# Slot norms and gammas taken off the slot embeddings and applied at four later places, in a decoder layer with a soft mixture of experts

## The chip, the cores and the metric

One Trainium2 chip, eight cores. Each core runs the whole layer for one of the eight sequences; nothing is exchanged. The time is the device time of the slowest core in microseconds, and lower is better.

## The reference

Per sequence, x has 256 tokens of 256 features. First self-attention with relative positions and then cross-attention on 120 context tokens, 16 heads each, are added to x. The change touches the third part, a soft mixture of experts on x after a layer norm:

```python
n = jnp.linalg.norm(x, axis=-1, keepdims=True)
rmsnorm: x / jnp.maximum(n, 1e-12) * SCALE * gamma        # SCALE = 16
xn = rmsnorm(x, norm_gamma)
sn = rmsnorm(slot_embeds, slot_norm_gamma)                # 8 experts x 128 slots x 256
logits = jnp.einsum('bnd,esd->bnes', xn, sn)
dispatch = jax.nn.softmax(logits, axis=1)                 # over the tokens
combine = jax.nn.softmax(logits.reshape(b, n, e * s), axis=-1)   # over all slots
slots = jnp.einsum('bnd,bnes->besd', xn, dispatch)
h = gelu(slots @ w1 + b1);  eo = h @ w2 + b2              # per expert
out = jnp.einsum('bmd,bnm->bnd', eo, combine)
```

So each slot embedding needs the inverse of its own norm (one number per slot) and gamma times 16 (one number per feature) before it is multiplied with the tokens.

## The kernel before

The order of the work is written out by hand for each engine: five instruction streams, tied by semaphores. Nothing is scheduled automatically, so an instruction runs when all before it on its engine have been issued and its semaphores are there.

**Self-attention** runs in 16 steps g (one step: 16 query positions in two score tiles of 128 x 256). Per step TensorE computes the scores (lines 110 to 112 and 1074) and transposes the probabilities of step g-2 (line 1098); VectorE takes the row maxima (753), inverts the sums (760) and copies the transposed probabilities out of PSUM (771); ScalarE takes the exponentials (516); GpSimd normalises (371). Cross-attention follows in eight steps (16 to 23) of the same kind.

**The slots** are prepared in gaps of these steps. ScalarE squares and sums them in steps 3 to 6 (581) and multiplies both gammas by 16 in step 7 (572, 573); GpSimd takes the roots (420). In step 8 VectorE clamps and inverts the norms (`scale_slots`, 821 to 823) and then scales the embeddings in place, one instruction of 128 x 256 per expert (827): experts 0 and 1 in step 8, 2 and 3 in step 9, 4 to 7 in step 10. TensorE's `transpose_slots(j)` (1153, steps 9 to 12) waits for two scaled experts, and from j = 2 on for the low part of the pair two before, whose PSUM bank it takes over. A pair j of experts, transposed, fills one bank: two chunks c of 128 features, with 256 slots each. ScalarE copies it out rounded (`slot_t.hi`, line 585) and VectorE subtracts that from the bank to get the rest (`split_slots`, 832). High and low parts are multiplied separately later on.

**The routing stage** starts once the tokens of the third norm are transposed. For each pair j TensorE computes the column logits (`col_logits`, 1276 to 1281): slots on the partitions, two experts of 256 tokens each in a bank. VectorE takes the negated maximum over the tokens (`col_maximum`, 907), ScalarE the exponentials with that as bias (`col_exponentials`, 614), and a copy of the logits (`copy_logits`, 619), from which the row softmax is made later. VectorE normalises the columns (911, 914), TensorE transposes them (1290), ScalarE rounds them (`disp_hi`, 626), VectorE takes the rest (`disp_lo`, 921), and TensorE forms the expert inputs (`fill_slots`, 110 to 112), which ScalarE copies out (630). Behind `split_dispatch(3)` VectorE's queue has two roundings of second expert weights (936) and the two row maxima (925); behind these stand ScalarE's row exponentials (634), the load of the Gelu table, the first hidden layers (668, 673) and the rounding of the transposed combine weights (662), of which VectorE takes the rest (931). TensorE's first `outputs(0)` (lines 110 to 112 again) waits for the hidden layer and for these combine weights.

**The experts** follow one after the other on TensorE up to the end.

A number that belongs to a slot is read by an instruction as a pointer operand: `bias=col_max[:, j, s:s + 1]` is one number per partition out of SBUF.

## Time and profile before

| | |
|---|---|
| median of 3 runs | 182.85 us (182.64 to 182.92) |
| the profiled execution: its own time | 181.07 us |
| its span, on the slowest core (core 1) | 179.3 us (all cores: 176.8 to 179.3) |
| TensorE busy | 168.2 us, 94% of the span |
| its weight loads | 138.7 us, 77% |
| ScalarE busy | 105.5 us, 59% |
| VectorE busy | 104.7 us, 58% |
| GpSimd busy | 88.9 us, 50% |
| mean granted clock of TensorE, core 1 | 0.990 of full speed |
| chain that ended last | TensorE 62%, VectorE 16%, ScalarE 10%, issue 4%, DMA 3% |

All times in what follows are of this one profiled execution, in us from the start of its span on core 1. The span is the time from the first to the last instruction; the execution's own time has the launch around it and is 1.8 us longer. Instructions of one engine may overlap a little in the records: one begins about 0.1 us before the end of its forerunner where it waits for nothing. "Issue" stands for an engine's waiting for nothing that the profile knows. PE is TensorE, PEld its weight loads, DVE VectorE, ACT ScalarE, POOL GpSimd. The records show each product of full float32 matrices as two.

### The profile page before, as it was taken

The page shows a single profiled execution, that of the slowest core. Times are in us where ns is not written, and L with a number is a line of the kernel's source. Part 1 is how long each engine was busy: PE and PEld are TensorE (multiplying, and loading weights), DVE is VectorE, ACT ScalarE, POOL GpSimd, SP SyncE. Part 2 cuts the span into 40 slices and gives each one's busy share as a digit, 9 for nine tenths or more (in the row PEclk, how much of TensorE's full clock was granted, in tenths as well). Part 3 has the DMA queues.
Part 4 walks back from the last instruction along what each step waited for, and adds up shares of the span by engine and source line. Part 5 has one row for each costly group of instructions (what it writes and reads, how often), then busy time and mean ns, then how long its engine had stood idle before and what let it go on. Part 6 is the DMA issues. An engine that isn't in the chain of part 4 may idle for free.

```text
span 179.3 us, 3724 instructions; the slowest of 8 cores (176.8 to 179.3 us)
## 1 busy us (share of the span) xinstructions
PE 168.2 (94%) x1420; PEld 138.7 (77%) x1420; DVE 104.7 (58%) x228; ACT 105.5 (59%) x320; POOL 88.9 (50%) x79
## 2 busy tenths in 40 slices
PE   7869999999999999899799999997999999999993
PEld 7657666666676657564558999996999999999992
DVE  3395564737996874689855396905733424335253
ACT  2144747885343345778631398299896696787700
POOL 5184256356693744474713100794075664854900
PEclk9999999999999999999879999999999999999999
DMA  5999999300000000599998000000069999000001
GB/s 86 272 297 302 347 288 309 121 0 0 0 4 0 0 4 0 199 290 263 285 304 285 24 4 0 0 4 0 0 194 316 292 303 276 32 0 4 0 0 59
DMA packets 13841, 23.14 MB, mean 129 GB/s; under 512 B 768, under 2 KB 10752, under 8 KB 13696
## 3 DMA queue, kind: packets, MB, share of 16 engines
q1 hardware_dynamic: 13824, 22.91, 42.0%
q8 instruction: 11, 0.18, 0.4%
q14 instruction: 6, 0.05, 0.1%
HBM read 22.64 MB, written 0.26 MB: 128 GB/s over the span
## 4 chain that ended last, share of the span: by engine, by line
PE 62%; DVE 16%; ACT 10%; issue 4%; DMA 3%; POOL 2%; DVEq 1%; SPq 1%
PE banks L1342 12%; PE banks L110 9%; PE banks L1074 8%; PE banks L111 7%; PE banks L112 7%; DVE slot_emb L827 4%; PE banks L1098 3%; DMA rel_raw<-in_rel_window 3%; ACT prob L516 3%; DVE q_masked L718 2%; PE banks L1143 2%; DVE neg_max L753 2%; PE banks L1125 1%; PE banks L1077 1%; PE banks L1037 1%
## 5 line engine op out<-in xcount | busy, mean ns | idle before, releaser
L516 ACT ACTIVATE prob<-banks,neg_max 128x256 f32<-128x256 f32 (+1 forms) x64 | 26.0, 421 | 23.1 <-DVE neg_max L753 23.1
L371 POOL TENSOR_TENSOR prob<-prob,rsum 128x512 f32<-128x512 f32 (+2 forms) x24 | 24.8, 1035 | 26.4 <-DVE rsum L760 23.7
L942 DVE TENSOR_TENSOR hid_lo<-banks,hid_hi 128x512 fp32r<-128x512 f32 x16 | 11.1, 692 | 30.3 <-ACT hid_hi L673 30.2
L463 POOL TENSOR_TENSOR w_split_lo<-early_w,w_split_hi 128x2048 fp32r<-128x2048 f32 x4 | 19.1, 4792 | 17.5 <-DVE w_split_hi L936 12.6
L753 DVE TENSOR_REDUCE neg_max<-banks 128x2 f32<-128x512 f32 (+1 forms) x24 | 16.2, 673 | 17.1 <-PE banks L1074 15.2
L463 POOL TENSOR_TENSOR w_split_lo<-late_w,w_split_hi 128x2048 fp32r<-128x2048 f32 x4 | 18.4, 4591 | 15.0 <-ACT w_split_hi L678 15.0
L1074 PE MATMUL banks<-kt,q_by_head 128*64 128x256 f32 x128 | 20.9, 404 | 0.0
L110 PE MATMUL banks<-w_split_hi,hid_hi 128*128 128x256 f32 x64 | 18.7, 292 | 1.6 <-issue 1.6
L668 ACT ACTIVATE banks<-banks,lasting 128x128 f32<-128x128 f32 x64 | 17.8, 344 | 2.8 <-PE banks L1342 2.5
L112 PE MATMUL banks<-w_split_lo,hid_hi 128*128 128x256 f32 x64 | 18.1, 283 | 0.0
L111 PE MATMUL banks<-w_split_hi,hid_lo 128*128 128x256 f32 x64 | 18.1, 283 | 0.0
L1342 PE MATMUL banks<-inp,early_w 128*128 128x128 f32 x128 | 14.9, 275 | 0.0
L1342 PE MATMUL banks<-inp,late_w 128*128 128x128 f32 x128 | 14.9, 275 | 0.0
L1342 PEld LDWEIGHTS banks<-inp,late_w 128*128 128x128 f32 x128 | 14.6, 192 | 0.0
L1342 PEld LDWEIGHTS banks<-inp,early_w 128*128 128x128 f32 x128 | 14.6, 192 | 0.0
L771 DVE COPY prob_t<-banks 128x512 f32<-128x512 f32 (+1 forms) x21 | 14.1, 673 | 0.4 <-PE banks L1098 0.4
L110 PEld LDWEIGHTS banks<-w_split_hi,hid_hi 128*128 128x128 f32 x64 | 12.3, 192 | 1.8 <-issue 1.8
L516 ACT ACTIVATION_READ_ACCUMULATOR prob<-banks,neg_max 128x1 f32 x64 | 13.3, 208 | 0.0
L110 PE MATMUL banks<-rel_hi,q_by_pos_hi 128*128 128x256 f32 x32 | 12.2, 382 | 0.1
L111 PEld LDWEIGHTS banks<-w_split_hi,hid_lo 128*128 128x128 f32 x64 | 12.3, 192 | 0.0
L112 PEld LDWEIGHTS banks<-w_split_lo,hid_hi 128*128 128x128 f32 x64 | 12.2, 191 | 0.0
L110 PEld LDWEIGHTS banks<-rel_hi,q_by_pos_hi 128*128 128x128 f32 x32 | 6.0, 188 | 6.7 <-issue 6.4
(160 smaller groups left out, 392.0 us busy)
## 6 DMA issues: line engine op xcount, KB each, us to landing
early_w<-in_w SPq DMA_DIRECT2D x8, 1024.0 KB, 12.7
late_w<-in_w SPq DMA_DIRECT2D x8, 1024.0 KB, 14.2
slot_emb<-in_slot_embeds SPq DMA_DIRECT2D x1, 1024.0 KB, 14.5
b<-in_b SPq DMA_DIRECT2D x1, 1024.0 KB, 4.6
cross_kv<-in_cross_kv SPq DMA_DIRECT2D x1, 641.0 KB, 9.4
cross_q<-in_cross_q SPq DMA_DIRECT2D x1, 641.0 KB, 11.3
queries<-in_queries SPq DMA_DIRECT2D x1, 384.0 KB, 4.9
values<-in_values SPq DMA_DIRECT2D x1, 384.0 KB, 7.1
```

The costliest lines, as they stand in the source:

```text
L110: nc.tensor.matmul(out, a.hi, b.hi, start=start, stop=False)
L111: nc.tensor.matmul(out, a.lo, b.hi, start=False, stop=False)
L112: return nc.tensor.matmul(out, a.hi, b.lo, start=False, stop=stop)
L371: nc.gpsimd.tensor_tensor(rows, rows, along(rsum[:, g % ROWS, own], "p (s a) -> p s a", (P, own.stop - own.start, size), a=1), ALU.mult).t ...
L463: nc.gpsimd.tensor_tensor(part.lo[:], w2_of(e), part[:].hi_value(), ALU.subtract).then_inc(w2_lo, 1)
L516: m = nc.scalar.activation(prob[:, r, s * size:(s + 1) * size], score_bank(g)[:, s * size:(s + 1) * size], ACT.Exp, bias=neg_max[:, r, s:s ...
L668: m = nc.scalar.activation(hidden[:, k, :], hidden[:, k, :], ACT.Gelu, bias=b1[:, e, n * HK // 2 + k:n * HK // 2 + k + 1])
L753: nc.vector.tensor_reduce(neg_max[:, g % ROWS, :groups], score_bank(g)[:, :groups * size].rearrange("p (s j) -> p s j", s=groups), AX.X, A ...
L771: nc.vector.tensor_copy(to, transposed).then_inc(pt_ready, 1)
L942: nc.vector.tensor_tensor(part.lo, hidden_bank(e, n), part.hi_value(), ALU.subtract).then_inc(h_lo, 1)
L1074: m = nc.tensor.matmul(bank[g % RING][rows, to], q_by_head[:, c, n].rearrange("p h i -> p (h i)"), kt[:, c, :], start=False, stop=True)
L1342: m = nc.tensor.matmul(bank[4 + (2 * e + n) % 4][:, k % 4 * P:(k % 4 + 1) * P], w1_of(e)[:, c, k * P:(k + 1) * P], inp[:, c, e * SLOTS:(e ...
```

## The change

The slot embeddings are no longer scaled in place; `transpose_slots` transposes them as they were loaded and waits for their load alone. In the place of `scale_slots` stands `invert_slots` in step 10: the clamp and the reciprocal. After the transposition a feature has a partition of its own, so gamma is one number per partition of chunk c; it is loaded as two columns in place of 256 (`lasting` shrinks from 288 to 161 KB) and applied where the bank is read: by ScalarE as the scale of two copies of 256 columns, by VectorE in a `scalar_tensor_tensor` that multiplies the bank by gamma and subtracts the high part.

The inverse norm comes in later. The column logits lack it; a slot is a partition there, so it is one number per partition of each half of a bank. It is positive, so the maximum of the raw logits times the inverse norm is the maximum: `col_maximum` writes `raw_max`, waits for it, and multiplies two columns by `slot_inv` into `col_max`. The exponentials get it as their scale beside the bias, and the logits are copied with it as scale, in two halves.

```diff
-    "lasting": (("gamma", D), ("slot_gamma", D), ("b1", E * HK)),
+    "lasting": (("gamma", D), ("slot_gamma", C), ("b1", E * HK)),
...
                     act.wait_ge(slot_psum, j + 1)
-                    nc.scalar.copy(slot_t.hi[:, :, j * 2 * SLOTS:(j + 1) * 2 * SLOTS],
-                                   bank[6 + j % 2].rearrange("p (c n) -> p c n", c=C)).then_inc(slot_hi, 1)
+                    if j == 0:
+                        act.wait_ge(gamma_scaled, 2)
+                    for c in range(C):
+                        m = nc.scalar.activation(slot_t.hi[:, c, j * 2 * SLOTS:(j + 1) * 2 * SLOTS], slot_bank(j)[:, c * 2 * SLOTS:(c + 1) * 2 * SLOTS],
+                                                 ACT.Copy, scale=slot_gamma[:, c:c + 1])
+                    m.then_inc(slot_hi, 1)
...
             def col_exponentials(j):
                 act.wait_ge(col_max_ready, j + 1)
+                if j == 0:
+                    act.wait_ge(slot_inverse, 1)
...
                     m = nc.scalar.activation(col_prob[:, j % RING, s, :], bank[j][:, s * S:(s + 1) * S], ACT.Exp,
-                                             bias=col_max[:, j, s:s + 1], accum_out=col_sum[:, j, s:s + 1])
+                                             bias=col_max[:, j, s:s + 1], scale=slot_inv[:, 2 * j + s:2 * j + s + 1], accum_out=col_sum[:, j, s:s + 1])
...
             def copy_logits(j):
-                nc.scalar.copy(log[:, j, :], bank[j]).then_inc(log_ready, 1)
+                for s in range(2):
+                    m = nc.scalar.activation(log[:, j, s * S:(s + 1) * S], bank[j][:, s * S:(s + 1) * S], ACT.Copy, scale=slot_inv[:, 2 * j + s:2 * j + s + 1])
+                m.then_inc(log_ready, 1)
...
-            def scale_slots(j):
-                if j == 0:
-                    dve.wait_ge(slot_root, 2)
-                    nc.vector.tensor_scalar(slot_clamped[:], slot_norm[:], 1e-12, None, ALU.max)
-                    dve.drain()
-                    nc.vector.reciprocal(slot_inv[:], slot_clamped[:])
-                    dve.drain()
-                    dve.wait_ge(gamma_scaled, 2)
-                for e in (2 * j, 2 * j + 1):
-                    nc.vector.scalar_tensor_tensor(slot_emb[:, e, :], slot_emb[:, e, :], slot_inv[:, e:e + 1], slot_gamma, ALU.mult, ALU.mult).then_inc(slot_scaled, 1)
+            def invert_slots():
+                dve.wait_ge(slot_root, 2)
+                nc.vector.tensor_scalar(slot_clamped[:], slot_norm[:], 1e-12, None, ALU.max)
+                dve.drain()
+                nc.vector.reciprocal(slot_inv[:], slot_clamped[:]).then_inc(slot_inverse, 1)
...
-                nc.vector.tensor_tensor(part.lo, bank[6 + j % 2].rearrange("p (c n) -> p c n", c=C), part.hi_value(), ALU.subtract).then_inc(slot_lo, 1)
+                for c in range(C):
+                    part = slot_t[:, c, j * 2 * SLOTS:(j + 1) * 2 * SLOTS]
+                    m = nc.vector.scalar_tensor_tensor(part.lo, slot_bank(j)[:, c * 2 * SLOTS:(c + 1) * 2 * SLOTS], slot_gamma[:, c:c + 1], part.hi_value(),
+                                                       ALU.mult, ALU.subtract)
+                m.then_inc(slot_lo, 1)
...
-                for j in {8: (0,), 9: (1,), 10: (2, 3)}.get(g, ()):
-                    scale_slots(j)
+                if g == 10:
+                    invert_slots()
...
-                nc.vector.tensor_reduce(col_max[:, j, :], bank[j].rearrange("p (s n) -> p s n", s=2), AX.X, ALU.max, negate=True).then_inc(col_max_ready, 1)
+                nc.vector.tensor_reduce(raw_max[:, j, :], bank[j].rearrange("p (s n) -> p s n", s=2), AX.X, ALU.max, negate=True).then_inc(raw_max_ready, 1)
+                dve.wait_ge(raw_max_ready, j + 1)
+                nc.vector.tensor_tensor(col_max[:, j, :], raw_max[:, j, :], slot_inv[:, 2 * j:2 * j + 2], ALU.mult).then_inc(col_max_ready, 1)
...
             def transpose_slots(j):
-                pe.wait_ge(slot_scaled, 2 * j + 2)
+                if j == 0:
+                    pe.wait_ge(slots_in, DMA)
```

Three places show how the instructions stand. VectorE in attention steps 8 to 10, before (753 the maximum, 760 the inverse sums, 771 the probability copy):

```order
L823 RECIPROCAL slot_inv<-slot_clamped 128x8
L827 SCALAR_TENSOR_TENSOR slot_emb<-slot_emb,slot_inv,lasting 128x256 x2
L771 COPY prob_t<-banks 128x32x16
L753 TENSOR_REDUCE neg_max<-banks 128x2
L760 RECIPROCAL rsum<-sums 128x2
L827 SCALAR_TENSOR_TENSOR slot_emb<-slot_emb,slot_inv,lasting 128x256 x2
L771 COPY prob_t<-banks 128x32x16
L753 TENSOR_REDUCE neg_max<-banks 128x2
L760 RECIPROCAL rsum<-sums 128x2
L827 SCALAR_TENSOR_TENSOR slot_emb<-slot_emb,slot_inv,lasting 128x256 x4
L771 COPY prob_t<-banks 128x32x16
L832 TENSOR_TENSOR slot_t_lo<-banks,slot_t_hi 128x2x256
```

and VectorE in steps 10 and 11 of the change (765, 772 and 783 are now these three lines):

```order
L765 TENSOR_REDUCE neg_max<-banks 128x2
L772 RECIPROCAL rsum<-sums 128x2
L832 TENSOR_SCALAR slot_clamped<-slot_norm 128x8
L834 RECIPROCAL slot_inv<-slot_clamped 128x8
L783 COPY prob_t<-banks 128x32x16
L840 SCALAR_TENSOR_TENSOR slot_t_lo<-banks,lasting,slot_t_hi 128x256 x2
L765 TENSOR_REDUCE neg_max<-banks 128x2
L772 RECIPROCAL rsum<-sums 128x2
L783 COPY prob_t<-banks 128x32x16
L840 SCALAR_TENSOR_TENSOR slot_t_lo<-banks,lasting,slot_t_hi 128x256 x2
```

The eight scalings are gone, the clamp has moved from step 8 to step 10, and each subtraction has become two.

ScalarE in the routing stage, before:

```order
L614 ACTIVATE col_prob,col_sum<-banks,col_max 128x256 x2
L619 COPY log<-banks 128x512
L614 ACTIVATE col_prob,col_sum<-banks,col_max 128x256 x2
L619 COPY log<-banks 128x512
L626 CAST disp_hi<-banks 128x512
L614 ACTIVATE col_prob,col_sum<-banks,col_max 128x256 x2
L626 CAST disp_hi<-banks 128x512
L614 ACTIVATE col_prob,col_sum<-banks,col_max 128x256 x2
L630 COPY inp<-banks 128x2x256
L626 CAST disp_hi<-banks 128x512
L619 COPY log<-banks 128x512 x2
```

and in the change:

```order
L624 ACTIVATE col_prob,col_sum<-banks,col_max,slot_inv 128x256 x2
L630 ACTIVATE log<-banks,slot_inv 128x256 x2
L624 ACTIVATE col_prob,col_sum<-banks,col_max,slot_inv 128x256 x2
L630 ACTIVATE log<-banks,slot_inv 128x256 x2
L638 CAST disp_hi<-banks 128x512
L624 ACTIVATE col_prob,col_sum<-banks,col_max,slot_inv 128x256 x2
L638 CAST disp_hi<-banks 128x512
L624 ACTIVATE col_prob,col_sum<-banks,col_max,slot_inv 128x256 x2
L642 COPY inp<-banks 128x2x256
L638 CAST disp_hi<-banks 128x512
L630 ACTIVATE log<-banks,slot_inv 128x256 x4
```

The order is the same; the exponentials have one operand more, and four copies of 512 columns are eight of 256. Behind these rows stand, in both, one more copy of expert inputs and the last rounding.

VectorE at the start of that stage, in the change:

```order
L917 TENSOR_REDUCE raw_max<-banks 128x2
L919 TENSOR_TENSOR col_max<-raw_max,slot_inv 128x2
L917 TENSOR_REDUCE raw_max<-banks 128x2
L919 TENSOR_TENSOR col_max<-raw_max,slot_inv 128x2
L923 RECIPROCAL col_inv<-col_sum 128x2
L926 TENSOR_SCALAR col_prob<-col_prob,col_inv 128x256 x2
```

Each maximum has its multiplication right behind it; before, the rows with `slot_inv` were not there.

## Rows read from the trace of the kernel before

**Rows 1.** Busy time by stretch: engines (instructions), granted clock, DMA share, GB/s.
```profile
43.10:55.00 11.90, 11.73 (x133) 7.85 (x132) 11.67 (x21) 4.47 (x16) 7.95 (x10) 1.00 0.01 1
```

**Rows 2.** Groups by shape, VectorE: busy us, mean ns, idle time before.
```profile
L827 DVE SCALAR_TENSOR_TENSOR slot_emb<-slot_emb,slot_inv,lasting 128x256 f32<-128x256 f32 x8 | 6.9, 907 | 0.1
```

**Rows 3.** Chain of waits, 50 to 55 us: start, us, what.
```profile
50.30 3.32 DVE slot_emb L827 x4
...
54.97 0.63 PE banks L1153 x4
```

**Rows 4.** Timeline of TensorE in slot steps: start, us, instruction, idle before.
```profile
45.70 0.66 PE L1098 MATMUL banks<-consts,prob 128*128 128x128 f32 x4
...
46.73 0.36 PE L110 MATMUL banks<-rel_hi,q_by_pos_hi 128*128 128x256 f32 x1
...
54.14 0.66 PE L1098 MATMUL banks<-consts,prob 128*128 128x128 f32 x4
54.97 0.63 PE L1153 MATMUL banks<-consts,slot_emb 128*128 128x128 f32 x4 [0.17 <-DVE slot_t_lo L832]
...
58.46 0.66 PE L1098 MATMUL banks<-consts,prob 128*128 128x128 f32 x4
58.95 0.60 PE L1153 MATMUL banks<-consts,slot_emb 128*128 128x128 f32 x4
59.31 0.36 PE L110 MATMUL banks<-rel_hi,q_by_pos_hi 128*128 128x256 f32 x1
```

**Rows 5.** Timeline of the weight loads, at the first context products.
```profile
49.99 1.69 PEld L1125 LDWEIGHTS banks<-prob_t,vz 128*32 128x32 f32 x64 [0.17 <-issue]
```

**Rows 6.** Timeline of VectorE, the last maximum of the self-attention.
```profile
67.19 0.69 DVE L753 TENSOR_REDUCE neg_max<-banks 128x2 f32<-128x512 f32 x1 [1.15 <-PE banks L1074]
```

**Rows 7.** Groups by shape, VectorE: prices of two forms.
```profile
L987 DVE SCALAR_TENSOR_TENSOR result<-banks,comb_inv,x_res 128x256 f32<-128x256 f32 x2 | 0.9, 480 | 0.7 <-PE banks L112 0.7
...
L821 DVE TENSOR_SCALAR slot_clamped<-slot_norm 128x8 f32<-128x8 f32 x1 | 0.2, 151 | 0.0
```

**Rows 8.** Timeline of VectorE, an instruction and one that waits for it.
```profile
129.18 0.42 DVE L950 TENSOR_TENSOR banks<-banks,b 128x256 f32<-128x256 f32 x1
129.63 0.42 DVE L952 CAST outs_hi<-banks 128x256 fp32r<-128x256 f32 x1
```

**Rows 9.** Groups by shape, ScalarE: prices.
```profile
L488 ACT ACTIVATE q_by_head<-qt,consts 128x256 f32<-128x256 f32 x8 | 4.0, 511 | 0.0
L614 ACT ACTIVATE col_prob<-banks,col_max 128x256 f32<-128x256 f32 x8 | 3.7, 473 | 2.2 <-DVE col_max L907 2.2
...
L619 ACT COPY log<-banks 128x512 f32<-128x512 f32 x4 | 2.3, 598 | 0.0
...
L549 ACT CAST xt_hi<-banks 128x256 fp32r<-128x256 f32 x2 | 0.7, 372 | 4.2 <-PE banks L1002 4.2
```

**Rows 10.** Timeline of ScalarE, two instructions with a bias operand, merged.
```profile
14.89 0.84 ACT L498 ACTIVATE kt<-banks,bks 128x256 f32<-128x256 f32 x2 [0.28 <-PE banks L1023]
```

**Rows 11.** Timeline of ScalarE in the routing stage.
```profile
102.06 0.47 ACT L614 ACTIVATE col_prob<-banks,col_max 128x256 f32<-128x256 f32 x1 [2.22 <-DVE col_max L907]
...
104.42 0.58 ACT L619 COPY log<-banks 128x512 f32<-128x512 f32 x1
104.99 0.59 ACT L626 CAST disp_hi<-banks 128x512 fp32r<-128x512 f32 x1
...
106.86 0.59 ACT L626 CAST disp_hi<-banks 128x512 fp32r<-128x512 f32 x1 [0.36 <-PE banks L1290]
```

**Rows 12.** Chain of waits at the end of the routing stage.
```profile
110.75 0.60 ACT disp_hi L626
...
111.98 2.35 DVE w_split_hi L936 x2
```

**Rows 13.** Timeline of TensorE, the first expert output.
```profile
125.78 0.36 PE L110 MATMUL banks<-w_split_hi,hid_hi 128*128 128x256 f32 x1 [1.61 <-issue]
```

**Rows 14.** Busy time by stretch, as rows 1, in the cross-attention.
```profile
88.00:90.00 2.00, 1.80 (x5) 1.33 (x6) 1.08 (x4) 0.68 (x2) 0.89 (x2) 0.58 1.03 232
```

More of the change, by code:

```diff
@@ L217, in decoder_layer @@
     xt3 = third.halves("xt3", [P, C, S])
-    col_max, col_sum, col_inv = (third.sb(n, [P, EP, 2]) for n in ("col_max", "col_sum", "col_inv"))
+    raw_max, col_max, col_sum, col_inv = (third.sb(n, [P, EP, 2]) for n in ("raw_max", "col_max", "col_sum", "col_inv"))
     row_max, comb_sum, comb_inv = (third.sb(n, [P, T]) for n in ("row_max", "comb_sum", "comb_inv"))
@@ L243, in decoder_layer @@
     k2_psum, k2_ready, v2_psum, v2_ready = sems("k2_psum k2_ready v2_psum v2_ready")
-    slot_sq, slot_root, slot_scaled, slot_psum, slot_hi, slot_lo, gamma_scaled = sems("slot_sq slot_root slot_scaled slot_psum slot_hi slot_lo gamma_scaled")
+    slot_sq, slot_root, slot_inverse, raw_max_ready, slot_psum, slot_hi, slot_lo, gamma_scaled = sems("slot_sq slot_root slot_inverse raw_max_ready slot_psum slot_hi slot_lo gamma_scaled")
     s_psum, max_ready, exp_neg_ready, one_ready, exp_ready, rsum_ready, norm_ready, norm_ready_act, pt_psum, pt_ready, pt_ready_act = sems(
@@ L296, in context_bank, with slot_bank @@
         return bank[c if (layer, t) == (1, T - 1) else 4].rearrange("p (c n) -> p c n", c=C)
+    def slot_bank(j):
+        return bank[6 + j % 2]
     def hidden_bank(e, n):
@@ L816, in split_xt3 @@
                 nc.vector.tensor_tensor(xt3.lo[:, :, cols], bank[6 + t][:, :D].rearrange("p (c n) -> p c n", c=C), xt3[:, :, cols].hi_value(), ALU.subtract).then_inc(xt3_lo, 1)
-            def scale_slots(j):
-                if j == 0:
-                    dve.wait_ge(slot_root, 2)
-                    nc.vector.tensor_scalar(slot_clamped[:], slot_norm[:], 1e-12, None, ALU.max)
-                    dve.drain()
-                    nc.vector.reciprocal(slot_inv[:], slot_clamped[:])
-                    dve.drain()
-                    dve.wait_ge(gamma_scaled, 2)
-                for e in (2 * j, 2 * j + 1):
-                    nc.vector.scalar_tensor_tensor(slot_emb[:, e, :], slot_emb[:, e, :], slot_inv[:, e:e + 1], slot_gamma, ALU.mult, ALU.mult).then_inc(slot_scaled, 1)
+            def invert_slots():
[3 more added lines that the diff above has]
+                nc.vector.reciprocal(slot_inv[:], slot_clamped[:]).then_inc(slot_inverse, 1)
             def split_slots(j):
-                part = slot_t[:, :, j * 2 * SLOTS:(j + 1) * 2 * SLOTS]
                 dve.wait_ge(slot_hi, j + 1)
-                nc.vector.tensor_tensor(part.lo, bank[6 + j % 2].rearrange("p (c n) -> p c n", c=C), part.hi_value(), ALU.subtract).then_inc(slot_lo, 1)
+                for c in range(C):
[3 more added lines that the diff above has]
+                m.then_inc(slot_lo, 1)
             for g in range(PAIRS):
@@ L1152, in transpose_slots @@
                     for e in range(2):
-                        m = nc.tensor.transpose(bank[6 + j % 2][:, (c * 2 + e) * P:(c * 2 + e + 1) * P], slot_emb[:, 2 * j + e, c * P:(c + 1) * P], ident)
+                        m = nc.tensor.transpose(slot_bank(j)[:, (c * 2 + e) * P:(c * 2 + e + 1) * P], slot_emb[:, 2 * j + e, c * P:(c + 1) * P], ident)
                 m.then_inc(slot_psum, 1)
@@ L1408, in lay_out @@
         "xbq": columns(get["L0_xattn_bq"]), "xbk": columns(get["L0_xattn_bk"]), "xbv": every_row(get["L0_xattn_bv"]), "xbp": every_row(get["L0_xattn_bp"]),
-        "gamma": every_row(get["L0_ffn_norm_gamma"]), "slot_gamma": every_row(get["L0_ffn_slot_norm_gamma"]),
+        "gamma": every_row(get["L0_ffn_norm_gamma"]), "slot_gamma": columns(get["L0_ffn_slot_norm_gamma"]),
         "b1": get["L0_ffn_b1"].reshape(E, HK, P).transpose(2, 0, 1).reshape(P, E * HK),
```

## The prediction, made before any run of the change

> **What bounds the kernel now.** Four views, in this order. First the busy time by stretch: from 43.1 to 55 us, the three steps of attention in which the slots are scaled, TensorE is busy 11.73 us of 11.9 and VectorE 11.67 [rows 1], so the table alone does not say which of the two holds the stretch. Then the chain of waits: it runs over VectorE there, through the eight scalings at line 827 (0.907 us each, 6.9 in all [rows 2]), and hands over to TensorE only at 54.97, when the third slot transpose gets its bank [rows 3]. A reader who stops here would book a gain of six microseconds. Third, the starts of TensorE's instructions, which show how late it really was: that is the table from which the first term comes [rows 4]. Fourth, the routing stage (101 to 112 us): ScalarE works there with next to no pause, and what it ends with, the rounding of the last dispatch tile at 110.75, releases VectorE's subtraction, the two weight roundings at 111.98 that are queued behind it, and all that follows up to the first expert output on TensorE at 125.78 [rows 11 to 13]. From there TensorE alone holds the end.
>
> **Part 1: the scaling goes.** VectorE loses 6.9 us of line 827. What TensorE gets of it is read from its starts. Undisturbed, a probability transpose is followed by the slot transpose 0.49 us later and by the next scores 0.85 us later (58.46, 58.95, 59.31 [rows 4]). In the step of the first slot pair the scores came 1.03 us behind the transpose (45.70, 46.73): 0.18 lost. In the step of the third pair the slot transpose came 0.83 behind (54.14, 54.97): 0.34 lost. Elsewhere in the stretch I find the natural spacing. VectorE was late, but TensorE had its own work to do meanwhile. Gain: **-0.52 us**. Ends: -0.34 if only the last wait is one the change removes, -0.75 if some quarter of a microsecond more hides in gaps that I take for natural.
>
> What covers the rest of this part: the hi copy becomes two scaled copies per pair on ScalarE (about 0.25 us more, four times; price below), but ScalarE was busy only 4.47 of the 11.9 us [rows 1]. The lo part becomes two scalar_tensor_tensor of 256 columns; with 0.48 each for that form out of PSUM [rows 7] a pair steps on by about 0.76 where the one subtraction took 0.60, so VectorE gets back 0.16 four times. The last maximum of the self-attention, behind all four, waits 1.15 us for TensorE [rows 6]: absorbed. Moved next to them, the clamp and the reciprocal are as before. slot_gamma as columns shortens one load by 127 KB and one scaling on ScalarE; nobody waits for either. All of that at zero; if the cover were gone, 0.3 us.
>
> **Part 2: the routing stage pays.** Three additions, priced from rows.
> - A column maximum gets a second instruction on VectorE that waits for the first. A dependent follower starts 0.03 us after its forerunner's end (129.18 plus 0.42, then 129.63 [rows 8]), and an instruction of a few columns takes 0.15 [rows 7]: 0.18 until ScalarE may start.
> - The logit copy of 512 columns (0.598, and the follower about 0.49 later) becomes two of 256 with a scale from memory. Copies of 256 without an operand take 0.372; with a bias from memory 0.473 out of PSUM; with a scale from memory 0.511 out of SBUF; two of the kind with 0.47 stand in 0.84, so one steps on by 0.37 [rows 9, 10]. A pair is then 0.74 against 0.50: +0.24, four times, 0.96. Ends: 0.05 a pair if the scale is free (0.27 a copy), 0.32 if the 0.511 holds.
> - The exponential has a bias from memory already and now gets the scale from memory too. No row has both. From below: nothing. From above and my value: another step of 0.10, the difference of 0.473 and 0.372 [rows 9]. Eight instructions: 0.80.
>
> On this last point the Trainium skill (ScalarE: Activation LUTs, What ACT_TABLE_LOAD costs) speaks against the change: each operand that is a [128,1] pointer adds about 93 ns, scale and bias alike. By it the eight exponentials would cost 0.74 us, the sum 0.06 less. For one pointer the trace agrees (0.10 [rows 9]); none here shows two.
>
> Sum on ScalarE: 0.18 + 0.96 + 0.80 = 1.94 us before the last dispatch rounding. What its queue can absorb is its idle time: between 102.06 and 110.75 there is one idle entry, 0.36 at 106.86, which is 0.46 of slack since neighbours overlap by 0.10, and some 0.09 before 104.99, since the copy at 104.42 lets its follower go 0.49 later [rows 11]. So 1.94 - 0.55 = 1.39, and I take **+1.4 us** at 110.75. VectorE gets only the four small multiplications, 4 x 0.18 = 0.72, and TensorE nothing of its own, so ScalarE's sum is the longest of the three. From 110.75 on it is passed on in full: VectorE is idle before the subtraction, the weight roundings and row maxima wait in its queue, ScalarE waits for them, and TensorE waits 1.61 us before 125.78 [rows 12, 13], which becomes about 2.4. Ends of this part: 0.3 (the 0.18 and two cheap pairs) and 1.7.
>
> **The sum.** Against the profiled execution (span 179.3, its own time 181.07): -0.52 + 1.39 = +0.87 us. The median of the runs shown is 182.85, which is 1.8 above the profiled execution; I add the same difference there: 182.85 + 0.87 = **183.7 us**. Less than 0.2%, or 0.37 us, can't be told from no change.
>
> **Rivals.**
> 1. The scale from memory costs an exponential nothing, the copies as priced. Then what remains before 110.75 is the 0.18, 0.48 for the last two pairs, and the first two pairs' 0.48 vanish in the 0.55 of idle time: 0.66 - 0.52 = +0.14, 183.0 us, no measurable change. For it: no row has both operands. Against: one operand costs a step in every row. Chance 0.20.
> 2. Faster: the operand is free on the copies too, so that a scaled copy of 256 columns lets its follower start after 0.27 us as a plain one does. The stage then pays 0.18 and 0.10 for the last two pairs, and part 1 gains 0.70 because the gap of 0.17 before the context products [rows 5] is a wait as well: 0.28 - 0.70 = -0.42, 182.4 us. It decides once the stage's price lies 0.37 us under part 1's gain. Against: the 0.511 against 0.372 [rows 9]. Chance 0.12.
> 3. Much faster: the chain of waits is right as it stands, TensorE's matmuls would close up, and most of the 6.9 us returns: about 178 us. Against: the starts of rows 4. Chance 0.04.
> 4. Much slower: the longer idle stretch of TensorE before 125.78 costs it the clock. On this core it ran at 0.58 of full speed (2.4 GHz), so mostly at 1.2 GHz, in the 2 us from 88 on [rows 14] after a stretch of several short waits; 4 us at that level would lose 4 x 0.42 = 1.7 us: 185.4. Against: the pause of 1.61 us was followed by full clock. Chance 0.06.
>
> **How the numbers follow.** My forecast has 0.58: its own range is 183.3 to 184.1 (exponential step 0.05 to 0.12, part 1 between 0.34 and 0.75). Faster: rivals 2 and 3, 0.16. Within 0.2%: rival 1, 0.20. Slower: the forecast and rival 4, 0.64. The range takes in the forecast, rival 1 and the near side of rival 2, and leaves out rivals 3 and 4 and the far side of 2: 182.5 to 184.4.
>
> **What would show it.** In the changed profile: no line 827; TensorE's scores 0.85 us behind the transpose in each slot step, and the end of the attention scores half a microsecond earlier; the exponentials of the routing stage at 0.57 us against 0.473 and log copies of 256 columns at 0.47 in pairs 0.74 apart; from the first column maximum to the last dispatch rounding 1.4 us more than the 9.4 of before; TensorE's idle time before the first expert output about 2.4 us. Wrong if the exponentials stay at 0.47, if ScalarE still has idle time before the last roundings (then VectorE or TensorE holds the stage), or if the attention part is shorter by far more than 0.5 us.

## The result: slower by 1.4%, more than predicted

| kernel | median, us | runs | ratio to before, 95% interval |
|---|---|---|---|
| before | 182.86 (182.64 to 182.92) | 4 | |
| the change | 185.31 (185.09 to 185.87) | 4 | 1.0141 [1.0117, 1.0165] |

That is +2.45 us where +0.87 was forecast, and outside the range. The direction was right. Before and after, I cut each core's run into five stretches between instructions that both kernels have, which takes out when a core's input arrived. Each length is the same on all cores to 0.03 us, save for what the clock adds and for core 5 of the change, whose first stretch took 57.44:

| stretch, us | before | change |
|---|---|---|
| first masked queries to the last maximum of the self-attention | 57.54 | 57.00 |
| from there to the first column maximum | 32.53 | 32.88 |
| from there to the last dispatch rounding | 9.41 | 10.65 |
| from there to the first expert output on TensorE | 15.04 | 15.10 |
| from there to the result | 50.37 | 52.9 to 54.2 |

Line 1 is part 1 of the prediction, line 3 is part 2. Lines 2 and 5 stand nowhere in its sum: 0.35 us in which VectorE stands still, and more than 2.5 us of clock.

**The slot steps.** TensorE's timeline of the change (core 2, the slowest), in the two steps that answer to [rows 4]:

```profile
46.33 0.66 PE L1110 MATMUL banks<-consts,prob 128*128 128x128 f32 x4
46.82 0.60 PE L1166 MATMUL banks<-consts,slot_emb 128*128 128x128 f32 x4
47.18 0.36 PE L110 MATMUL banks<-rel_hi,q_by_pos_hi 128*128 128x256 f32 x1
...
54.59 0.66 PE L1110 MATMUL banks<-consts,prob 128*128 128x128 f32 x4
55.08 0.60 PE L1166 MATMUL banks<-consts,slot_emb 128*128 128x128 f32 x4
```

The slot transpose comes 0.49 behind the probability transpose in both steps, and in the first the scores come 0.85 behind it. Before, the scores of the first step came 1.03 behind, and the slot transpose of the second 0.83. The stretch is 0.54 shorter; forecast was 0.52. The 6.9 us that VectorE lost [rows 2] bought just that, as the starts of TensorE had said and the chain had not.

**The routing stage.** ScalarE's timeline in the change (core 2; the short reads of the sums are left out), to be read against [rows 11]:

```profile
102.62 0.57 ACT L624 ACTIVATE col_prob<-banks,col_max,slot_inv 128x256 f32<-128x256 f32 x1 [2.41 <-DVE col_max L919]
...
103.17 0.56 ACT L624 ACTIVATE col_prob<-banks,col_max,slot_inv 128x256 f32<-128x256 f32 x1
...
103.72 0.84 ACT L630 ACTIVATE log<-banks,slot_inv 128x256 f32<-128x256 f32 x2
104.43 0.58 ACT L624 ACTIVATE col_prob<-banks,col_max,slot_inv 128x256 f32<-128x256 f32 x1
...
107.78 0.65 ACT L638 CAST disp_hi<-banks 128x512 fp32r<-128x512 f32 x1
108.40 0.56 ACT L624 ACTIVATE col_prob<-banks,col_max,slot_inv 128x256 f32<-128x256 f32 x1
...
110.44 1.59 ACT L630 ACTIVATE log<-banks,slot_inv 128x256 f32<-128x256 f32 x4
111.88 0.63 ACT L642 COPY inp<-banks 128x512 f32<-128x512 f32 x1
112.34 0.65 ACT L638 CAST disp_hi<-banks 128x512 fp32r<-128x512 f32 x1
```

An exponential takes 0.57 and lets the next one start after 0.55, against 0.47 and 0.47; two halves of the logits step on by 0.71 (103.72 to 104.43), four by 1.44. In the kernel before, one whole copy stepped on by 0.52 (102.98 to 103.50 on core 1) and the last two by 1.03. The idle 0.36 before the second dispatch rounding is gone. In its place stands a small wait for VectorE: behind the rounding at 107.78 the next exponential starts after 0.62 and not after 0.48, when the multiplication of the last maximum, 0.16 us long from 108.20 on, has ended. The prices are those of the prediction, 0.09 to 0.10 for an operand. By the Trainium skill (ScalarE: Activation LUTs, What ACT_TABLE_LOAD costs) scale and bias cost some 93 ns each when they are [128,1] pointers, and this first row with both agrees: 0.57 against 0.47 with one.

**The late residual.** The chain of waits of core 3 in the change, at the residual of token tile 1 in the third norm:

```profile
92.58 0.71 PE banks L1155 x2
93.30 0.03 issue
93.33 0.02 DVEq L788
93.35 0.41 issue
93.76 0.42 DVE x_res L789
```

TensorE is done at 93.30 and VectorE's wait (L788) is over at 93.35, but the addition that is next in the queue starts 0.41 us later, with nothing that the profile knows between them. In the kernel before it starts 0.11 us after TensorE's end at 93.59 (core 3, a line of the chain of waits and one of VectorE's timeline):

```profile
92.89 0.70 PE banks L1143 x2
93.70 0.42 DVE L777 TENSOR_TENSOR x_res<-banks,x_res 128x256 f32<-128x256 f32 x1 [0.57 <-PE banks L1143]
```

**The clock.** The first expert output on core 4 of the change, with TensorE's pause before it, and busy time by stretch there; the last three numbers of such a row are the granted clock, the DMA share and GB/s:

```profile
126.16 0.47 PE L110 MATMUL banks<-w_split_hi,hid_hi 128*128 128x256 f32 x1 [2.02 <-issue]
```

```profile
124.00:126.00 2.00, 0.14 (x2) 0.00 (x0) 1.71 (x3) 2.00 (x4) 0.00 (x0) 1.00 0.00 0
126.00:128.00 2.00, 1.84 (x9) 1.88 (x10) 1.88 (x4) 1.97 (x8) 0.00 (x0) 0.56 0.00 0
128.00:130.00 2.00, 2.00 (x12) 2.00 (x12) 0.76 (x2) 0.88 (x3) 0.00 (x0) 0.59 0.00 0
130.00:132.00 2.00, 2.00 (x20) 2.00 (x19) 1.13 (x3) 1.15 (x1) 0.00 (x0) 1.00 0.00 0
136.00:140.00 4.00, 4.00 (x34) 4.00 (x33) 1.97 (x4) 2.01 (x2) 2.15 (x2) 0.88 0.97 272
140.00:144.00 4.00, 4.00 (x32) 4.00 (x32) 0.69 (x1) 3.41 (x10) 3.81 (x1) 0.81 1.00 308
```

The kernel before restarts on its core 4 at 125.13 after 1.62 us and keeps the full clock (from again_before, below; in its first profile no core shows less than full clock between 92 and 177 us):

```profile
125.00:127.00 2.00, 1.87 (x16) 1.90 (x17) 1.87 (x4) 1.97 (x8) 0.00 (x0) 1.00 0.00 0
127.00:129.00 2.00, 2.00 (x20) 2.00 (x19) 1.09 (x4) 1.52 (x4) 0.00 (x0) 1.00 0.00 0
```

Two different things stand in the rows of the change. TensorE pauses until 126.16, then works for some 3.4 us at 1.2 GHz (0.5 of full speed; a product takes 0.41 and not 0.28), then at full speed. I call this the spell. It is on cores 4 to 7, and costs 1.5 us (read in again_after and routing_alone below, where nothing else slows the stretch). Later, from about 136 to 155, the clock is 0.81 on every core. In the profiled execution of before neither is there; but that execution (181.07) was 1.8 us faster than its own timed runs.

### The profile page after: what moved, and what is told of

It reads as the page before. It is cut to its first block, busy times and chain, and to the rows that moved or that the text cites. A ratio compares the mean times of both kernels' runs of the same rounds, so it can differ in the third digit from the quotient of the medians.

```text
span 183.6 us, 3731 instructions; the slowest of 8 cores (181.9 to 183.6 us)
## 1 busy us (share of the span) xinstructions
PE 170.7 (93%) x1420; PEld 141.1 (77%) x1420; DVE 99.6 (54%) x228; ACT 107.8 (59%) x328; POOL 87.8 (48%) x79
## 4 chain that ended last, share of the span: by engine, by line
PE 66%; ACT 13%; DVE 9%; issue 4%; DMA 3%; POOL 1%; DVEq 1%; SPq 1%
PE banks L1355 12%; PE banks L1086 10%; PE banks L110 10%; PE banks L111 7%; PE banks L112 7%; PE banks L1110 5%; DMA rel_raw<-in_rel_window 3%; ACT prob L520 3%; PE banks L1137 2%; ACT col_prob L624 2%; PE banks L1155 2%; DVE q_masked L730 2%; PE banks L1089 1%; PE banks L1049 1%; DVE w_split_hi L948 1%
## 5 line engine op out<-in xcount | busy, mean ns | idle before, releaser
L1355 PE MATMUL banks<-inp,late_w 128*128 128x128 f32 x128 | 16.3, 291 | 0.0
L1355 PEld LDWEIGHTS banks<-inp,late_w 128*128 128x128 f32 x128 | 16.0, 207 | 0.0
L110 PEld LDWEIGHTS banks<-w_split_hi,hid_hi 128*128 128x128 f32 x64 | 12.8, 200 | 2.2 <-issue 2.2
L111 PEld LDWEIGHTS banks<-w_split_hi,hid_lo 128*128 128x128 f32 x64 | 12.8, 201 | 0.0
L112 PEld LDWEIGHTS banks<-w_split_lo,hid_hi 128*128 128x128 f32 x64 | 12.8, 201 | 0.0
```

Of the source, the lines that this page charges most:

```text
L110: nc.tensor.matmul(out, a.hi, b.hi, start=start, stop=False)
L111: nc.tensor.matmul(out, a.lo, b.hi, start=False, stop=False)
L112: return nc.tensor.matmul(out, a.hi, b.lo, start=False, stop=stop)
L1355: m = nc.tensor.matmul(bank[4 + (2 * e + n) % 4][:, k % 4 * P:(k % 4 + 1) * P], w1_of(e)[:, c, k * P:(k + 1) * P], inp[:, c, e * SLOTS:(e ...
```

## The experiments

These theories were open. Of the 0.81 level: **A**, a state of the chip that the kernel before has too; **B**, the change brings it. Of the spell: **C**, the longer pause of TensorE before the first expert output, and **D**, the load after it, or chance. Of the 0.35: **I**, a place in VectorE's stream of instructions, and **II**, what the slot edit does to other engines. The runs went to four other chips (the medians of before there: 181.21, 181.44, 183.53, and 182.61 and 183.56 on the last), so ratios are compared, not times.

### The same two kernels on another chip: again_before, again_after

> The kernel before, unchanged, profiled once more. Theory A (the 0.81 clock is a state of the whole chip in the expert stage that also the kernel before has in most executions, and its first profile happened to miss): ratio 1.000, but the new profile shows all cores at 0.81 for some 10 us or more between 130 and 170 us, span near 181 us, mean clock 0.98 to 0.99. Theory B (only the changed kernel brings the clock down, by its longer pause before the first expert output): span 179.3 again, full clock after 100 us.

> The changed kernel, unchanged, beside the others on one chip. Ratio about 1.013. Both theories: attention part 0.53 us shorter, residual of the second token tile 0.35 late, routing stage 1.24 longer. Theory A: 0.81 for about 20 us, of which the kernel before has about half. Theory B: 0.81 for about 20 us, of which the kernel before has nothing.

Measured, beside 181.21 for before: again_before 180.83 (ratio 0.9989 [0.9962, 1.0016]) and again_after 183.10 (1.0124 [1.0091, 1.0156]). No core of either shows 0.81. So the loss is there without the 0.81 level, and here the change did not bring that level, which speaks against B; and A's other half, that before has the level too, this chip could not show. The other four differences are there to 0.03 us (57.00, 32.88, 10.65, 15.10), and four cores (1, 2, 3, 5) have the spell; from the first expert output to the result these take 51.87 and the others 50.36.

### The routing part alone: routing_alone

```
the kernel before, and
  raw_max -> col_max as in the change, but times unit_scale (ones)
  col_exponentials, copy_logits: scale=unit_scale[:, 2 * j + s:2 * j + s + 1]
```

> The kernel before with the routing stage of the change alone (scales and the extra multiplication with ones, so the data are the same). Sum of the prediction: +1.4, by the trace of the change +1.24 us from first column maximum to last rounding. The 0.35 us late residual before the stage should be gone if it comes from the VectorE stream ahead of it. Theory A: time about 1.2 to 1.4 us above before (ratio 1.007). Theory B: the 0.81 clock comes with it, ratio 1.013 or more.

183.13 us, 1.0120 [1.0084, 1.0156]. The attention is as before (57.54), the third norm too (32.53), the routing stage 10.66, and five cores show the spell. The routing part by itself thus costs all that the change costs, spell and all; what part 1 gains, the late residual takes back for the most part.

### The slot part alone, its scaling on ScalarE: act_scales

```
-                for j in {8: (0,), 9: (1,), 10: (2, 3)}.get(g, ()):
-                    scale_slots(j)
+                if g == 8:
+                    invert_slots()
```
ScalarE, steps 8 to 11, ahead of the slot transposes:
```
+    for e in (2 * (g - 8), 2 * (g - 8) + 1):
+        m = nc.scalar.activation(slot_emb[:, e, :], slot_emb[:, e, :], ACT.Copy, scale=slot_inv[:, e:e + 1])
+    m.then_inc(slot_scaled, 1)
```
gamma out of PSUM as in the change; logits and exponentials as before.

> The attention part of the change alone: gamma out of PSUM as in the change, but ScalarE multiplies the slot embeddings by the inverse norm in place in steps 8 to 11, and the routing stage is that of before. Expected: attention part 0.52 us shorter, routing stage unchanged at 9.41. If the late residual (0.35) stays, 0.2 us faster than before, if it goes, 0.5 us (ratio 0.997 to 0.999). Theory B: full clock in the expert stage as in the first profile of before. Theory A: 0.81 there for about as long as the kernel before has it.

181.40 us, 1.0009 [0.9980, 1.0039]: no difference. The stretches say why: 57.00 (-0.54, so ScalarE had the room), then 32.88 (+0.35, the late residual again), then 9.41 and 15.05 as before, and no spell. The late residual goes with the slot part, and the spell with the routing part.

### Where in VectorE's stream: act_pad5, act_pad1

```
             nc.vector.memset(zeros[:], 0.0).then_inc(zeros_set, 1)
+            for _ in range(5):          # act_pad1: range(1)
+                dve.drain()
```

> The kernel act_scales with five more instructions on VectorE, all at its very start, where it waits for its input (five drains behind the clearing of the zeros). Nothing else. In act_scales the residual of token tile 1 in the third norm began 0.36 us later than in the kernel before, with no releaser that explains it; it was instruction 189 of VectorE's stream there and is 194 in the kernel before, which the five bring back. Theory I (the delay belongs to a place in VectorE's instruction stream, such as the edge of a block of instructions that is being fetched): the delay is gone, from the last maximum of the self-attention to the first column maximum it is 32.53 us again and not 32.88, the attention part keeps its 0.54, and the time is 0.5 us under the kernel before (ratio 0.997). Rival II (the delay belongs to what the slot edit does to TensorE, GpSimd or the semaphores there): 32.88 stays, ratio 0.999 to 1.001.

180.57 us beside 181.44, ratio 0.9958 [0.9932, 0.9985], and 32.53 on every core. Five idle instructions at a place where VectorE waits for its input take the delay away. It is the first version that is faster than before.

> act_scales with one more instruction at VectorE's start, where act_pad5 had five. The residual becomes instruction 190 and the wait ahead of it 189. If the delay sits at a fixed place of the stream, between what was 188 and 189, it now falls between the instruction ahead of the wait and the wait, where VectorE waits 0.6 us for TensorE anyway: 32.53 us from the last self-attention maximum to the first column maximum. If it takes the full five to be rid of it: 32.88.

This kernel ran once, so only its stretches are read: 32.53 on the seven cores whose clock stayed up in it. One instruction is enough. VectorE's timelines of core 3, first in act_scales, then in act_pad1:

```profile
92.57 0.48 DVE L803 SCALAR_TENSOR_TENSOR xn<-xl,inv,lasting 128x256 f32<-128x256 f32 x1
94.00 0.42 DVE L791 TENSOR_TENSOR x_res<-banks,x_res 128x256 f32<-128x256 f32 x1 [0.94 <-PE banks L1155]
```

```profile
91.82 0.48 DVE L805 SCALAR_TENSOR_TENSOR xn<-xl,inv,lasting 128x256 f32<-128x256 f32 x1
92.88 0.43 DVE L793 TENSOR_TENSOR x_res<-banks,x_res 128x256 f32<-128x256 f32 x1 [0.57 <-PE banks L1157]
```

Theory I holds against II: nothing but the place of VectorE's instructions was changed, and the 0.35 us went. The same is seen on one chip in warm and warm_pad below, which differ by the five drains alone: 32.88 to 32.90 and 32.53 to 32.55, the cores with a spell at 88 us left out. In the change the wait for TensorE is the 188th of the stream and the addition behind it the 189th; one instruction more and the pair reads 189th and 190th, without a delay. What happens there stays open. It is no plain fixed place: in again_before the 188th waits 0.82 us for GpSimd (92.03 on core 3) and the 189th follows it at once (92.16). Nor is a fetch of instructions shown, which I had in mind: the packets of the queues for instructions that the trace of core 3 of the change has nearby lie at 86 and at 95 us, not at 93.3.

> The slot edit with its scaling moved to ScalarE, routing as in the kernel before, one more instruction at VectorE's start: the attention part 0.54 shorter, the third norm 32.53, all else as before. If that sum is what sets the time, ratio 0.997, between 0.994 and 1.0, whether or not this chip has the 0.81 level between 132 and 156 us. Rival: on a chip with that level a faster attention part buys nothing, 1.000.

182.14 beside 182.61, ratio 0.9988 [0.9959, 1.0018], on a chip that has the 0.81 level. The medians lie 0.47 apart, as the sum says, but the interval holds 1.0 and 0.997 alike: this run alone tells nothing. With act_pad5 it is a gain of a quarter to a half per cent, shown on one of two chips.

### Filling the pause: warm, warm_pad, warm8_pad

The change, and on TensorE between hidden(1) and outputs(0):
```
+                if e == 1:
+                    pe.wait_ge(h_lo, 1)
+                    keep_warm(12, bank[4])       # warm8_pad: 8
                 outputs(e - 1)
```
warm_pad and warm8_pad have the five drains on VectorE as well.

> The changed kernel, and behind hidden(1) of expert 1, where TensorE pauses for 2.0 us before the first expert output, twelve products of zeros of 128 columns (0.12 us each by the rows of the other such products) into the PSUM bank of expert 0's first half, which is free by then. The output is the same. Theory C (the 1.2 GHz spell that begins about the end of that pause comes from the pause): no core shows a granted clock of 0.5 to 0.6 between 124 and 132 us, all eight take 50.4 us from the first expert output to the result where some took 51.9, and the time of the slowest core falls by up to 1.5: ratio to the kernel before 1.004 to 1.006 instead of 1.012. Rival D (the spell comes from the load that follows, or at random): spells on several cores as before, ratio 1.012.

182.77 us, 1.0095 [1.0057, 1.0133]. No spell on any core: 50.36 from the first expert output to the result on all eight. But twelve products took 2.84 us and not 1.5, and the first expert output came 15.52 after the last dispatch rounding, 0.42 late. TensorE on core 1:

```profile
122.97 2.84 PE L1006 MATMUL banks<-zeros 128*128 128x128 f32 x24
125.57 0.36 PE L110 MATMUL banks<-w_split_hi,hid_hi 128*128 128x256 f32 x1
```

The records show a float32 product as two (it stands under the table of the profile before, and I forgot it): 24 records of 0.12 are 12 products of 0.24.

> Both at once in the changed kernel: the twelve products in the pause, and the five drains at VectorE's start. Theories C and I together: attention 0.54 less than before, third norm as before (32.53), routing 1.24 more, no spell behind the pause: +0.7 us, ratio 1.004. If either falls, its own mark stays: 32.88 for the one, 51.9 us on some cores for the other. The prediction's own sum (0.87) then is what is left of the change once the two things it did not have in it are taken out.

182.40 us, 1.0055 [1.0030, 1.0080]: 57.00, 32.53, 10.66, 15.51, 50.37 and no spell. The sum of the stretches is +1.18, and the medians lie 0.96 apart.

> As warm_pad, with eight products of zeros in the pause and not twelve. In warm a product took 0.24 us and not the 0.12 I had read, so that twelve ran 0.42 us past the release of the first expert output (15.52 us from the last dispatch rounding to it against 15.10). Eight end 0.2 us before it. Theories C and I: no spell behind the pause, 15.10 us again, the sum of the kernel is -0.54 + 1.24 + 0.06 = +0.76 us, ratio 1.004, which is the prediction's own sum to 0.1 us. Rival: what is left of the pause brings the spell back on some cores: 51.9 us there.

184.07 beside 183.53, 1.0034 [1.0004, 1.0063]; 57.00, 32.53, 10.66, 15.11, no spell, though 0.22 to 0.27 us of pause are left. This is the change without the two things that the prediction did not have in its sum: +0.76 by the stretches, +0.54 between the medians, and 0.87 was forecast.

### The pause alone: pause_alone

```
                 if e == 1:
+                    for k in range(2):
+                        nc.scalar.copy(square[:, k * P:(k + 1) * P], square[:, k * P:(k + 1) * P])
+                    nc.scalar.copy(slot_clamped[:], slot_clamped[:])
```
in the kernel before, on ScalarE, ahead of the roundings of the combine weights.

> The kernel before, with three useless small copies on ScalarE (128, 128 and 8 columns, each onto itself) ahead of the rounding of the combine weights, which releases the first expert output. They take some 0.4 us, so that TensorE's pause there is 2.0 us and not 1.61, and nothing else of the change is in it. Theory C (the pause alone brings the spell): granted clock of 0.5 to 0.6 soon after the pause on two to five of eight cores, 1.5 us more there from the first expert output to the result, ratio 1.006 to 1.009. Rival (it is the edit in the routing stage that does it, by its other timing): no core shows it, ratio 1.002, the 0.4 alone.

184.50 beside 183.56, 1.0059 [1.0027, 1.0091]. The pause is 2.10 to 2.12, and cores 0 and 7 have the spell. TensorE on core 7, and its stretches:

```profile
124.54 0.36 PE L110 MATMUL banks<-w_split_hi,hid_hi 128*128 128x256 f32 x1 [2.11 <-issue]
124.74 0.29 PE L111 MATMUL banks<-w_split_hi,hid_lo 128*128 128x256 f32 x1
124.86 0.39 PE L112 MATMUL banks<-w_split_lo,hid_hi 128*128 128x256 f32 x1
125.04 0.42 PE L110 MATMUL banks<-w_split_hi,hid_hi 128*128 128x256 f32 x1
```

```profile
122.00:124.00 2.00, 0.43 (x4) 0.24 (x3) 1.22 (x2) 2.00 (x5) 0.00 (x0) 1.00 0.00 0
124.00:126.00 2.00, 1.46 (x8) 1.49 (x9) 1.88 (x4) 1.97 (x8) 0.00 (x0) 0.72 0.00 0
126.00:128.00 2.00, 2.00 (x11) 2.00 (x11) 1.12 (x2) 1.27 (x4) 0.00 (x0) 0.50 0.00 0
```

The first products after the pause still run at full speed, and the clock falls 0.3 us later. Of the 0.94 us between the medians the added copies make 0.5 by themselves (15.54 from the last dispatch rounding to the first expert output, against 15.04). None of the change is in this kernel, so theory C stands: half a microsecond more of pause brings the spell, on some cores. All profiled executions together, by the length of that pause:

| pause before the first expert output | cores | with the spell |
|---|---|---|
| 1.61 to 1.71 us (before, again_before, act_scales, act_pad5, act_pad1, again_act_pad1, max_only, exp_only) | 64 | 0 |
| 2.00 to 2.12 us (the change, again_after, routing_alone, log_only, pause_alone) | 40 | 17 |
| filled with products (warm, warm_pad, warm8_pad) | 24 | 0 |

The executions without a trace agree. On the chip of again_before the mean granted clock over all cores and executions is 0.9964 for the kernel before, but 0.9915 for again_after and 0.9928 for routing_alone. One spell takes about 0.0095 off the mean of a core (3.4 us at half speed in 180), so the longer pause brings some 0.4 to 0.5 more of them per core. Why one core has the spell and its neighbour with the same pause has not, these runs do not show.

### The price of the routing part in its pieces: log_only, exp_only, max_only

Each is the kernel before with one of the three edits of routing_alone, and ran once: its stretches are read, not its time.

> The kernel before, with only the logit copies in two scaled halves (scale from memory, all ones), exponentials and maxima as they were. The routing stage (first column maximum to the last dispatch rounding) was 9.41 us and is 10.65 with all three additions. The prediction's theory: a pair costs 0.22 more than the one copy (measured in the changed kernel: halves that start 0.37 apart), four times 0.88, less the 0.55 of idle time on ScalarE that it can fill: +0.33 to +0.5. Rival (the stage is ScalarE's throughout and its idle time no slack): +0.88.

> The kernel before, with the scale from memory (ones) on the eight column exponentials alone. log_only took 9.96 us in the routing stage, 0.55 more than before, all three together 1.24. If ScalarE's queue takes the prices in a row, the exponentials (0.10 each, 0.80) lose what idle time they fill: +0.25 to +0.4. If they cost nothing of their own (rival 1 of the prediction): 0.0.

> The kernel before, with only the second instruction of the column maximum (a multiplication by ones). The prediction: 0.18 on the first maximum, which nothing hides, and the other three hidden behind ScalarE: +0.18. Rival: each of the four is on the path, +0.7.

| first column maximum to last dispatch rounding | us | over before |
|---|---|---|
| before | 9.41 | |
| exp_only | 9.45 | +0.04 |
| max_only | 9.79 | +0.38 |
| log_only | 9.97 | +0.56 |
| all three (routing_alone, the change) | 10.65 | +1.24 |

The log copies came out between my two values; the other two missed. ScalarE's groups by shape in exp_only:

```profile
L617 ACT ACTIVATE col_prob<-banks,col_max,unit_scale 128x256 f32<-128x256 f32 x8 | 4.5, 579 | 2.2 <-DVE col_max L910 2.2
```

Each exponential takes 0.58 and not 0.47 and lets its follower start 0.09 later, some 0.7 us in all, and the stage pays 0.04: six of the eight stand ahead of ScalarE's idle 0.37, which is gone in exp_only, and the small gaps between its copies, which I had taken for fixed, take in the rest. The second instruction of the maximum costs VectorE 0.18 four times. I had seen only the first on the path. On core 4 of max_only the second dispatch rounding is 0.18 late, VectorE's subtraction of the third dispatch tile 0.22, and the last copy of slot inputs on ScalarE 0.39: VectorE's queue is a second chain through this stage. The pieces give 0.98 together and 1.24 at once, since the idle time can be filled only once.

### The 0.81 level

The third and the fourth chip show it with every kernel that was profiled there, also with act_pad1, max_only and exp_only. Stretches of exp_only, core 4:

```profile
132.00:136.00 4.00, 4.00 (x34) 4.00 (x34) 2.38 (x5) 2.78 (x6) 2.72 (x1) 0.94 0.99 266
136.00:140.00 4.00, 4.00 (x32) 4.00 (x31) 0.69 (x1) 2.63 (x8) 3.43 (x1) 0.81 1.07 338
```

The kernel before ran there at 183.53, with a mean clock of 0.96 to 0.98 on all cores in every run; on the two chips without the level it ran at 181.2 and 181.4 with 0.98 to 1.0. No trace of the kernel before itself was taken on the chips with the level; its mean clock there, and exp_only and max_only, which differ from it in the routing stage alone, say that it has the level too. So theory A holds, as a statement on chips. The level costs 1 to 3 us from the first expert output to the result (51.2 to 53.2 without a spell, against 50.36). The Trainium skill (TensorE: Matmul & The Clock Gate, Seeing it yourself) tells of a limiter of peak current that takes a whole die to 13/16 of the clock once three of its cores run dense matmuls; the 0.81 on all cores agrees, and the two chips on which eight cores did the same work at 1.0 do not. Nor is it always one stretch for a whole die: in act_pad1 cores 0 and 1 had the level for 17.6 us, cores 2 and 3 for 20.7.

## Why the prediction was wrong, step by step

- **Part 1, -0.52: right.** Measured -0.54, with the starts of TensorE's instructions as the view that tells it. Its cover held where it was looked for: hi and lo copies, the last maximum.
- **Part 2, +1.39 and taken as +1.4: right in size, 0.15 too much, and partly by terms that cancel.** 1.24 measured, of which 0.20 lies ahead of the first exponential (forecast 0.18). By the starts on ScalarE the eight exponentials cost 0.67 (forecast 0.80) and the logit copies 0.74 (forecast 0.96 less the 0.09 of slack at 104.42); the gap of 0.46 was filled as forecast. What the sum had left out is VectorE: it took the four small multiplications to be hidden behind ScalarE's sum, but alone they cost 0.38 and not 0.18, and in the change ScalarE still waits 0.14 for the last of them. Alone the three cost 0.56, 0.04 and 0.38, so there is more slack for a single edit than the prediction counted. Passed on in full from 110.75 on: yes, +0.06.
- **"All of that at zero": wrong by 0.35.** Everything around part 1 was costed by engines and their waits. That VectorE's stream has five instructions fewer up to the third norm was not looked at, and with that a delay of 0.41 us appeared in it, 0.35 of it on the path, that the trace of before does not show at this place.
- **TensorE's longer idle time before 125.78, at no price in the sum and as rival 4 at a chance of 0.06: this is the step that failed.** The prediction saw the pause grow and had a row for what a fallen clock costs, and took "the pause of 1.61 was followed by full clock" as evidence that a longer one would be too. The pause became 2.02 (forecast 2.4; the work ahead of it came later too), and on about two cores of five the clock fell to 1.2 GHz for 3.4 us. The price was sized well (1.7 forecast, 1.5 measured). With the time set by the slowest of eight cores, two in five is nearly always.
- **The offset of 1.8 us** between the profiled execution and the median, carried over unchanged, was right to carry over. By the runs on other chips it is most likely the 0.81 level; no trace of a timed execution of the kernel before in the first pair shows it.

The sum: the stretches give -0.54 + 0.35 + 1.24 + 0.06 = +1.11 on each core. Again_after, where no 0.81 blurs it, was 1.9 us slower by the medians and 2.2 by the ratio (0.0124 x 181.2), so the spell is worth some 0.8 to 1.1 of its 1.50 to the slowest core: in the kernel before, too, the slowest core is one that has lost something, such as the 1.6 us of a spell at 88 us [rows 14]. In the first pair of runs the difference is 2.45, which is 1.58 more than forecast: 0.24 of that lies in the stretches, and 1.34 is left for the spell and for how the 0.81 level weighs on the two kernels; I can't split that.

The rivals: 1 (a scale that costs nothing) fell with the 0.57; 2 (faster) with it, and part 1 gave 0.54, not 0.70; 3 fell with the starts. 4 came true, its mechanism as written, beside both parts of the forecast: they were no alternatives. That its 185.4 lies 0.1 from the measured 185.31 is luck, since it holds neither the 0.35 of the late residual nor the 0.81 level, and the spell costs the slowest core less than 1.7. A forecast whose sum lengthens a pause of TensorE has to carry the clock's price with it, times a chance, rather than set it beside.

## What to carry to other kernels

A pause of TensorE that the clock survives says nothing of a pause that is a quarter longer: where an edit delays what ends a pause, price the clock (here 1.5 us on 17 of 40 cores), and fill the pause with products of zeros into a free bank if there is one. Count what they take: twelve overran the pause by 0.4 us, and eight fitted. Work moved onto the engine that holds a stage is paid once the idle time in that stage is full (1.24 us here for the three edits together), however idle that engine is over the span; the same work on an engine with slack in its own stage was free (the scaling on ScalarE in the attention steps, 0.996 to 0.999 of before with VectorE's stream set right). And when a stretch that the edit doesn't touch gets longer with no releaser, shift the instruction stream by one harmless instruction before looking for a cause among the waits.

## What the runs showed of the hardware that was not expected

- With the residual's addition as 189th of VectorE's stream it started 0.41 us late on every core (the change, again_after, act_scales, warm: 32.88); as 190th or 194th it did not (32.53).
- After a pause of 2.0 to 2.1 us TensorE's clock fell to 1.2 GHz in 17 of 40 cases, between 0.01 and 1.5 us after the restart, and rose again 3.4 us later; after 1.6 to 1.7 us in none of 64.
- Chips differ: on two of the four later chips every profiled kernel had 0.81 of the clock for 6 to 21 us in the expert stage, on the other two none had. The medians of the kernel before were 182.6 to 183.6 us on the former and 181.2 and 181.4 on the latter.
- An activation with bias and scale both from memory takes 0.57 on 256 columns out of PSUM, one with one operand 0.47, a copy without 0.37: each adds 0.10. The prediction had taken this price, without a row that has both operands.
